# A decoder layer on one core: score tiles as one stream of 16-slot steps, and the last two batches through all experts

## The chip, the cores and the metric

The kernel runs on one core of one Trainium2 chip. The metric is the device time in microseconds. Three runs of the kernel before gave 769.44, 775.06 and 781.59 us; their median is 775.06 us.

## The reference

Eight batches of 256 tokens with 128 features pass through one decoder layer in float32, with a layer norm behind each part:

```python
x1 = layernorm(x + sparse_attention(x))     # 8 heads; each query: 64 near keys, 32 far keys by an index score
x2 = layernorm(x1 + retention(x1, ctx, ctx))  # 16 heads of 8, decay mask
out = layernorm(x2 + moe(x2))               # 8 experts 128 -> 512 -> 128, top 2 per token, relu
```

In the sparse attention each query takes 96 keys: the 64 most recent ones (near), and the 32 older ones with the best index scores (far), which have to be found by a top-k and gathered.

## The kernel before

Everything is one program per engine, written in the same order by one function, `program` (from line 425 on). It walks through steps; a step has `NS = 20` slots, and in a slot it calls the pieces of five pipelines, each of which belongs to another batch:

- **A** (`stage_a`, batch n+1 while batch n is scored): projections, index scores, top-k on VectorE (slots 5 to 11), rotation on GpSimd (A's own slots 6, 7, 9, 11), keys `kd` and queries `qall`. At A's slot 13 SyncE writes the chosen far keys to DRAM and loads them again, broadcast, as `sidx` (lines 523 to 532).
- **B** (`stage_b`, batch n): 16 score tiles of 16 queries. Tiles 0 to 3 (`T0 = 4`) are near tiles: one score matmul, maximum on VectorE, exponential on ScalarE, sum and division on VectorE, transposition and weighting on TensorE one and two slots later. Tiles 4 to 15 are far tiles: in addition VectorE makes one-hot matrices `oh` from `sidx` (lines 1605 to 1617, one for two tiles), TensorE gathers the far keys with them (line 958), VectorE multiplies them by a rotation into `gs` (line 1645), and there are 8 more score and 16 more weighting matmuls. Tiles stand in slots 0 to 15 of the step, near ones first; slots 16 to 19 hold no tile.
- **C** (`stage_c`, starts in slot 18 of the batch's own step): output projection, layer norm, retention through one PSUM bank `bC` that is used 17 times in turn, second layer norm, `x2`.
- **D** (`stage_d`, starts in slot 16 of the next step): router, counts.
- **Experts.** Batches 0, (1, 2), (3, 4) and (5, 6) form `GROUPS`. For each, `tile_list` (VectorE, lines 1789 to 1822, in slot 2) sorts the tokens by expert; GpSimd scatters them to DRAM with four indirect DMAs a batch (line 766); SyncE loads expert weights and then, when the scatter has landed, the sorted rows `xs` (lines 587 to 593). Then come 11 or 15 tiles of 128 rows with one expert each (`tile(g, k, q)`, in `TILE_SLOTS`; its first call, k = -2, transposes the rows of tile 0 on TensorE, lines 1144 to 1157, in slot 8, six slots behind the list). `collect` gathers the two results of every token with four indirect DMAs (lines 744 to 756), `summed` adds them and starts a layer norm, `normed` ends it and SyncE stores the rows.
- Batch 7 (`DENSE`) is not sorted: all 8 experts run over its 256 tokens (`dense(e)`, a unit each, lines 1206 to 1232).

The instructions of each engine run in the order written; a wait of one holds everything behind it on that engine, and a DMA's wait everything behind it on SyncE. The 15 tiles of group 3 and then the 8 dense units stand behind the last score tile. `xs`, `wt` (weights) have four buffers each, weights are asked for three tiles ahead.

## Time and profile before

| | us |
|---|---|
| three runs, median | 775.06 |
| the profiled execution | 777.96 |
| its span, first to last instruction | 776.2 |
| first to last exponential of a score tile | 51.7 to 641.5 |
| busy: TensorE matmul / VectorE / ScalarE / GpSimd | 662.9 / 474.1 / 369.4 / 273.6 |
| TensorE weight loads busy | 508.7 |
| mean granted TensorE clock, share of full | 0.846 |

The profiled execution has one span per core, here one; 1.8 us of its time lie outside the span. Matmul records overlap and their ends are modelled, so a busy TensorE is not one at its peak. The granted clock stands between 0.5 (1.2 GHz) and 1.0 (2.4 GHz) and is a mean over the stretch shown.

### The profile page before, as it was taken

The page shows a single profiled execution, that of the slowest core. Times are in us where ns is not written, and L with a number is a line of the kernel's source. Part 1 is how long each engine was busy: PE and PEld are TensorE (multiplying, and loading weights), DVE is VectorE, ACT ScalarE, POOL GpSimd, SP SyncE. Part 2 cuts the span into 40 slices and gives each one's busy share as a digit, 9 for nine tenths or more (in the row PEclk, how much of TensorE's full clock was granted, in tenths as well). Part 3 has the DMA queues.
Part 4 walks back from the last instruction along what each step waited for, and adds up shares of the span by engine and source line. Part 5 has one row for each costly group of instructions (what it writes and reads, how often), then busy time and mean ns, then how long its engine had stood idle before and what let it go on. Part 6 is the DMA issues. An engine that isn't in the chain of part 4 may idle for free.

```text
span 776.2 us, 18816 instructions
## 1 busy us (share of the span) xinstructions
PE 662.9 (85%) x6549; PEld 508.7 (66%) x6549; DVE 474.1 (61%) x1733; ACT 369.4 (48%) x1271; POOL 273.6 (35%) x451
## 2 busy tenths in 40 slices
PE   5469998998899899985998899979997998577795
PEld 4245775667467767763677677756686777366785
DVE  2628526875886587655875687568776674333324
ACT  4344435453546466524464666455454643233342
POOL 0335501821390136035910191048832001461052
PEclk9858565896789999955699999978999998669998
DMA  4080120020404420204034224231244221337751
GB/s 146 1 291 2 37 68 1 2 90 2 133 3 155 131 85 33 93 21 147 8 116 136 75 77 157 78 119 39 65 170 127 80 94 58 136 102 230 231 184 47
DMA packets 43413, 73.23 MB, mean 94 GB/s; under 512 B 7664, under 2 KB 31544, under 8 KB 42168
## 3 DMA queue, kind: packets, MB, share of 16 engines
q1 hardware_dynamic: 41528, 68.36, 27.6%
q0 software_dynamic: 1792, 3.67, 1.6%
q8 instruction: 53, 0.87, 0.5%
q14 instruction: 40, 0.33, 0.1%
HBM read 61.69 MB, written 10.32 MB: 93 GB/s over the span
## 4 chain that ended last, share of the span: by engine, by line
PE 58%; DVE 16%; issue 13%; ACT 5%; POOL 5%; DMA 1%; another core or an unknown queue 1%; DVEq 0%; SPq 0%; POOLq 0%
PE bM L813 8%; PE bG L958 7%; PE bH L1168 5%; PE bR L1185 5%; PE bM L1001 4%; PE bS L977 4%; PE bM L1006 3%; PE bC L1058 3%; PE bR L1090 3%; PE bW L813 2%; PE bC L813 2%; PE bS L974 2%; DVE sm L1708 2%; PE bC L1107 2%; PE bW L1185 2%
## 5 line engine op out<-in xcount | busy, mean ns | idle before, releaser
L1365 ACT ACTIVATE pp<-pp,nmx 128x224 f32<-128x224 f32 x96 | 46.5, 484 | 85.6 <-DVE nmx L1639 85.5
L1645 DVE TENSOR_TENSOR gs<-bG,rank_t 96x512 f32<-96x512 f32 x96 | 65.5, 682 | 17.2 <-PE bG L958 17.0
L1447 ACT ACTIVATE ht<-bH,wt 128x128 f32<-128x128 f32 x192 | 54.8, 369 | 37.8 <-PE bH L1168 37.8
L1377 ACT COPY pts<-bM 128x256 f32<-128x256 f32 x96 | 35.4, 368 | 65.1 <-PE bM L813 63.9
L713 POOL TENSOR_TENSOR r<-x,cst 128x256 f32<-128x256 f32 x8 | 5.8, 726 | 163.4 <-DVE x L1672 163.4
L1708 DVE TENSOR_TENSOR sm<-bC,cst 128x512 f32<-128x512 f32 x64 | 43.6, 682 | 32.1 <-PE bC L1107 24.2
L1168 PE MATMUL bH<-xt,wt 128*128 128x128 f32 x384 | 55.2, 290 | 8.1 <-issue 6.1
L958 PE MATMUL bG<-oh,kspl 128*96 128x512 f32 x160 | 61.9, 471 | 0.0
L1168 PEld LDWEIGHTS bH<-xt,wt 128*128 128x128 f32 x384 | 51.0, 204 | 9.6 <-issue 6.4
L813 PE MATMUL bM<-cst,ppn 128*128 128x128 f32 (+1 forms) x224 | 56.0, 322 | 1.2 <-DVE ppn L1627 1.1
L1627 DVE TENSOR_SCALAR ppn<-pp,rls 128x224 f32<-128x224 f32 (+1 forms) x128 | 48.1, 376 | 14.1 <-DVE rls L1624 0.5
L1001 PE MATMUL bM<-pts,ckw 96*32 96x64 f32 x512 | 52.5, 292 | 4.5 <-ACT ots L1385 4.5
L1639 DVE CUSTOM_DVE_ANT_0 pp<-bS,cst 128x224 f32<-128x224 f32 x96 | 36.6, 381 | 30.2 <-PE bS L977 29.0
L1185 PE MATMUL bR<-wt,ht 128*128 128x128 f32 x328 | 48.7, 295 | 3.5 <-ACT ht L1447 1.9
L1185 PEld LDWEIGHTS bR<-wt,ht 128*128 128x128 f32 x328 | 44.0, 204 | 9.5 <-ACT ht L1447 4.2
L1001 PEld LDWEIGHTS bM<-pts,ckw 96*32 96x32 f32 x512 | 19.5, 112 | 44.1 <-issue 43.5
L754 POOL DMA_INDIRECT gb<-expert_rows,slot x28 | 28.7, 1024 | 53.2 <-DMA expert_rows<-ot 46.1
L977 PE MATMUL bS<-gs,qall 96*32 96x128 f32 x768 | 43.7, 302 | 1.6 <-DVE gs L1645 0.2
L1006 PEld LDWEIGHTS bM<-pts,vgs 128*32 128x32 f32 x1536 | 44.9, 123 | 0.0
L1107 PE MATMUL bC<-qV,kS 128*128 128x512 f32 x64 | 35.7, 557 | 10.1 <-DVE sm L1708 4.8
L1006 PE MATMUL bM<-pts,vgs 128*32 128x16 f32 x1536 | 44.1, 199 | 0.0
L813 PE MATMUL bM<-cst,gs 32*128 32x32 f32 x384 | 43.6, 235 | 0.0
(288 smaller groups left out, 1638.2 us busy)
## 6 DMA issues: line engine op xcount, KB each, us to landing
wt<-in_experts SPq DMA_DIRECT2D x64, 578.0 KB
sidx<-far_slots SPq DMA_DIRECT2D x8, 1536.0 KB, 6.6
xs<-sorted_tokens SPq DMA_DIRECT2D x56, 64.0 KB, 3.7
expert_rows<-ot SPq DMA_DIRECT2D x56, 64.0 KB, 3.5
sorted_tokens<-acc SPq DMA_DIRECT2D x11, 256.0 KB, 7.9
cst<-shape_constants SPq DMA_DIRECT2D x1, 1603.5 KB, 6.3
xn<-in_x SPq DMA_DIRECT2D x8, 128.0 KB, 4.9
xr<-in_x SPq DMA_DIRECT2D x8, 128.0 KB, 3.1
```

Of the source, the lines that this page charges most:

```text
L813: return MM(dst, src, ident[lo:lo + n, lo:lo + n], is_transpose=True, start=True, stop=True)
L958: last = MM(w[0:96, :], table, oh[:, pair % 2, kt, SLOTS * (tile % 2):SLOTS * (tile % 2) + SLOTS], start=(n == 0), stop=(n == len(products ...
L977: last = MM(bS[32 * c:32 * c + 32, o + 96:o + SW], qall[0:96, p, 128 * tile + 32 * c:128 * tile + 32 * c + 32], gs[:, g % 2, 128 * c:128 * ...
L1001: last = MM(bM[32 * j:32 * j + 32, WEIGHED:WEIGHED + 64], near, pts[0:96, 0:128].rearrange("p (q a b) -> p b a q", a=4, b=2)[:, j, :, :], ...
L1006: last = MM(bM[32 * j:32 * j + 32, WEIGHED:WEIGHED + 64].rearrange("p (a q) -> p a q", a=4)[:, :, 4 * c:4 * c + 4], vgs[:, g % 2, 32 * c:3 ...
L1107: full(MM(w[:, :], kS[:, t, g, :], qV[:, g, :, :], start=True, stop=True))
L1168: last = MM(w[:, 128 * f:128 * f + 128], wt[:, t % NW, 128 * f:128 * f + 128], xt[:, t % 2, :], start=True, stop=True)
L1185: last = MM(w[:, 0:128], ht[:, t % 2, f, :], wt[:, t % NW, W2_AT + 128 * f:W2_AT + 128 * f + 128], start=(f == 0), stop=(f == 3))
L1447: last = AC(ht[:, t % 2, f, :], w[:, 128 * f:128 * f + 128], ACT.Relu, bias=wt[:, t % NW, FF + f:FF + f + 1])
L1627: TS(ppn[:, t % 2, 0:w], pp[:, t % 2, 0:w], rls[:, t % 2:t % 2 + 1], None, ALU.mult).then_inc(s_nrm.sem, 1)
L1645: TT(gs[:, g % 2, :].rearrange("p (t j) -> p t j", j=FAR), bG[0:96, :].rearrange("p (t j) -> p t j", j=FAR), rank_t[:, :].rearrange("p (o ...
L1708: free(TT(sm[:, u % 4, :].rearrange("p (v c) -> p v c", v=4), bC[:, :].rearrange("p (v c) -> p v c", v=4), C("causal").rearrange("p (o c) ...
```

## The change

A step now has 16 slots (`NS = NT`), one for each score tile, and the score tiles of all batches form one stream of 128 slots without empty ones (`stream(at_, q)`, with `at_` the slot T counted through). `ORDER` puts a near tile in slots 0, 4, 8 and 12 and far tiles between. A starts 16 slots ahead of its batch's first score slot (`START_A`) instead of 22, C at 18 slots behind it (slot 2 of the next step), D at 34. The one-hot matrices are made in the slots `HOT_AT` = -1, 1, 4, 7, 9, 12, so the first pair of a batch belongs to slot 15 of the step before.

The sorted groups are now (0, 1), (2, 3), (4, 5), with 15 tiles each (45, were 56), and batches 6 and 7 are dense: 16 units, were 8. `tile_list` stands in slot 6 of steps 3, 5 and 7 and the first row transposition (k = -2) in slot 8 of the same step. By `plan()`, `collect`, `summed` and `normed` of groups 0 and 1 stand in slots 8, 11, 12 (first batch) and 11, 14, 15 (second batch) of steps 5 and 7. In step 7 tiles stand in every slot from 8 on, and behind the last score slot (T = 127) in every slot to T = 137. The units of batch 6 stand at T = 133, 135 and 137 to 142, between the pieces of C of batch 7 (T = 130 to 145.5), those of batch 7 at T = 147 to 154, behind its router (T = 146). Tiles and units share the ring of four weight buffers (`RING`), asked for three ahead. The arithmetic of a tile or unit is not changed.

```diff
-NS = 20
-SCORES_AT = (5.5, 6, 7, 8, 9.5, 10.5, 11.5, 12.5)
-LEAD_A, LEAD_C, LEAD_D = 2, 2, 4
+NS = NT
+ORDER = (0, 4, 5, 6, 1, 7, 8, 9, 2, 10, 11, 12, 3, 13, 14, 15)
+FAR_NO = [sum(t >= T0 for t in ORDER[:s]) if ORDER[s] >= T0 else None for s in range(NT)]
+SLOT_OF = [FAR_NO.index(g) for g in range(NT - T0)]
+SLOT_OF_TILE = [ORDER.index(t) for t in range(NT)]
+HOT_AT = [SLOT_OF[2 * c] - 2 for c in range((NT - T0) // 2)]
+SCORES_AT = (6, 6.5, 7, 8, 10, 10.5, 11, 12)
...
-GROUPS = tuple((b, most_tiles(b)) for b in ((0,), (1, 2), (3, 4), (5, 6)))
-DENSE = NB - 1
-GROUP_OF = [next(g for g, (b, _) in enumerate(GROUPS) if n in b) for n in range(DENSE)]
+GROUPS = tuple((b, most_tiles(b)) for b in ((0, 1), (2, 3), (4, 5)))
+DENSE = (6, 7)
+GROUP_OF = [next(g for g, (b, _) in enumerate(GROUPS) if n in b) for n in range(DENSE[0])]
 FIRST_TILE = [sum(n for _, n in GROUPS[:g]) for g in range(len(GROUPS) + 1)]
 TILES = FIRST_TILE[-1]
-ALONE = 3
+UNITS = NE * len(DENSE)
+LAST = NB * NS
 NX, NW, NO, NG = 4, 4, 3, 2
...
-TILE_SLOTS = (0, 2, 4, 5, 8, 10, 13, 15, 17)
-LIST_SLOT, FIRST_SLOT = 2, 6
-END_SLOTS = (0, 1, 2, 3, 7, 8, 9, 9.5, 10, 11, 11.5, 12, 13, 13.5, 14, 15, 15.5, 16, 17, 17.5, 18, 19)
+TILE_SLOTS = (0, 2, 4, 6, 8, 9, 11, 13, 15)
+LIST_SLOT, FIRST_SLOT = 6, 8
+LATE_SLOTS = tuple(range(8, NS))
+UNIT_AT = tuple(LAST + k for k in (5, 7, 9, 10, 11, 12, 13, 14, 19, 20, 21, 22, 23, 24, 25, 26))
+END = LAST + 27
...
+            here = next(p for p in free if p >= NS * (batches[-1] + 2) + FIRST_SLOT)
...
+    for n in range(DENSE[0]):
+        here = ends[GROUP_OF[n]] + 2 + 3 * (n - GROUPS[GROUP_OF[n]][0][0])
+        for table, late in ((gather, 0), (first, 3), (second, 4)):
+            table[here + late] = n
...
+RING = weights_order()
+RING_TILE = [RING.index((False, t)) for t in range(TILES)]
+RING_UNIT = [RING.index((True, u)) for u in range(UNITS)]
...
+            listed = {NS * (b[-1] + 2) + LIST_SLOT: g for g, (b, _) in enumerate(GROUPS)}
+
+            def run(f, at_, start, length):
+
+                for n in range(NB):
+                    own = at_ - NS * n - start
+                    if 0 <= own < length:
+                        i = Inst(n, n % 2, n // 2)
+                        if own == 0:
+                            f(-1, i)
+                        f(own, i)
+
+            for T in range(-NS, END):
+                if T in listed:
+                    tile_list(listed[T])
+                run(stage_a, T, START_A, NS)
+                run(stage_c, T, START_C, NS)
+                run(stage_b, T + 1, 0, NS + 1)
+                if 0 <= T < LAST + 2:
+                    stream(T, 0)
+                run(stage_d, T, START_D, 4)
+                if T in TILE_AT:
+                    tile(*TILE_AT[T], 0)
+                run(stage_b, T + 1.25, 0, NS + 1)
+                if 0 <= T < LAST + 2:
+                    stream(T, 1)
+                run(stage_a, T + 0.5, START_A, NS)
+                run(stage_c, T + 0.5, START_C, NS)
+                if 0 <= T < LAST + 2:
+                    stream(T, 2)
+                if T in TILE_AT:
+                    tile(*TILE_AT[T], 1)
+                if T in UNIT_AT:
+                    dense(UNIT_AT.index(T))
+                if T in GATHER_AT:
+                    collect(GATHER_AT[T])
+                if T in SUM_AT:
+                    summed(SUM_AT[T])
+                if T in NORM_AT:
+                    normed(NORM_AT[T])
+                if T == UNIT_AT[NE] + 1:
+                    dense_end(0)
+            dense(UNITS)
+            dense_end(1)
...
-                if s in (1.25, 3.25, 5.25, 7.25, 9.25, 11.25):
-                    s = int(s)
-
-                    c = s // 2
+                s -= 1
+                if s - 0.25 in HOT_AT:
+
+                    c, p = HOT_AT.index(s - 0.25), i.par
                     if c == 0:
...
+                if q == 1 and 1 <= k + 1 < n:
+                    load_weights(RING_TILE[tile_no(g, k + 1)] + NW - 1)
```

## Rows read from the trace of the kernel before

**Rows 1.** Tile `pp`: the exponentials of all score tiles (duration ns min/median/max, first and last start).

```profile
L1365 ACT ACTIVATE pp<-pp,nmx x96: 466/482/503, 65.4 to 641.5; 128x224 f32<-128x224 f32 x96
...
L1365 ACT ACTIVATE pp<-bS,nmx x32: 323/341/402, 51.7 to 597.2; 128x96 f32<-128x96 f32 x32
```

**Rows 2.** Windows, batch steps 4 and 5, and all eight; columns in first line.

```profile
core 0: us, PE busy (x) PEld busy (x) DVE busy (x) ACT busy (x) POOL busy (x), PEclk, DMA share, GB/s
...
342.40:427.00 84.60, 73.00 (x732) 53.43 (x733) 56.53 (x212) 40.00 (x142) 34.60 (x58) 0.78 0.29 94
427.00:504.20 77.20, 72.89 (x825) 58.12 (x826) 54.01 (x199) 45.31 (x159) 22.63 (x46) 0.96 0.32 97
...
sum 589.80, PE 538.55 PEld 403.71 DVE 409.90 ACT 303.08 POOL 214.27; mean PE 67.32 PEld 50.46 DVE 51.24 ACT 37.89 POOL 26.78
```

**Rows 3.** Windows, the twelve far slots of steps 1 and 3, and of all eight.

```profile
138.90:177.80 38.90, 37.35 (x499) 26.52 (x497) 32.24 (x108) 20.45 (x70) 20.80 (x38) 0.91 0.14 46
...
283.60:326.90 43.30, 43.23 (x566) 33.76 (x565) 32.93 (x117) 26.53 (x90) 19.95 (x40) 1.00 0.24 75
...
sum 339.20, PE 332.13 PEld 246.55 DVE 255.77 ACT 180.94 POOL 159.38; mean PE 41.52 PEld 30.82 DVE 31.97 ACT 22.62 POOL 19.92
```

**Rows 4.** Timeline (start us, us) of a tile list of two batches, step 4.

```profile
347.11 0.19 DVE L1795 TENSOR_TENSOR flag<-taken,cst 128x32 f32<-128x32 f32 x1
...
348.90 1.04 POOL L766 DMA_INDIRECT sorted_tokens<-x,slot  x1 [4.73 <-DVE slot L1814]
...
350.29 0.16 DVE L1822 TENSOR_SCALAR lrow<-owner 1x16 int32<-1x16 f32 x1
...
357.91 0.97 POOL L766 DMA_INDIRECT sorted_tokens<-x,slot  x1 [0.31 <-issue]
...
361.24 1.75 SPq L562 DMA_DIRECT2D xs<-sorted_tokens  x4
361.60 0.49 DVE L1653 BATCH_NORM_STATS2 fst<-acc 128x6 f32<-128x128 f32 x2 [6.86 <-POOL acc L785]
```

**Rows 5.** Page, DMA issues: KB each, median us from issue to landing.

```profile
sidx<-far_slots SPq DMA_DIRECT2D x8, 1536.0 KB, 6.6
xs<-sorted_tokens SPq DMA_DIRECT2D x56, 64.0 KB, 3.7
expert_rows<-ot SPq DMA_DIRECT2D x56, 64.0 KB, 3.5
```

**Rows 6.** Timeline of GpSimd in step 6, after the tile list.

```profile
526.83 0.32 POOL L654 TENSOR_TENSOR ktab<-kr,ka 128x64 f32<-128x64 f32 x1 [4.89 <-ACT ka L1343]
...
543.49 1.03 POOL L754 DMA_INDIRECT gb<-expert_rows,slot  x1 [0.15 <-issue]
...
553.55 0.73 POOL L785 TENSOR_TENSOR acc<-acc,x 128x256 f32<-128x256 f32 x1
```

**Rows 7.** Timeline of TensorE, one tile in the stream (step 7).

```profile
640.95 1.16 PE L1185 MATMUL bR<-wt,ht 128*128 128x128 f32 x8
641.94 0.27 PE L813 MATMUL bR<-cst,xs 128*128 128x128 f32 x1
...
643.37 1.06 PE L1168 MATMUL bH<-xt,wt 128*128 128x128 f32 x8
```

**Rows 8.** Windows behind the last exponential, columns as in rows 2.

```profile
641.50:650.60 9.10, 9.10 (x123) 8.18 (x122) 3.49 (x21) 4.28 (x17) 0.00 (x0) 1.00 0.27 84
650.60:718.50 67.90, 45.11 (x308) 38.27 (x308) 24.64 (x91) 21.64 (x70) 25.87 (x30) 0.72 0.42 135
...
736.40:770.00 33.60, 29.86 (x194) 27.13 (x192) 11.87 (x47) 13.70 (x36) 16.03 (x18) 0.98 0.42 131
770.00:776.20 6.20, 0.26 (x2) 0.00 (x0) 2.60 (x12) 0.41 (x2) 0.00 (x0) 0.50 0.14 39
```

**Rows 9.** Timeline: far slots cast, then loaded again as `sidx`, slowest of eight.

```profile
84.44 0.24 DVE L1599 CAST jb<-ib 64x32 bf16<-64x32 uint32 x1
...
94.06 0.32 SPq L532 DMA_DIRECT2D sidx<-far_slots  x1
```

More of the change, by code:

```diff
@@ new lines, in build, with first_bank, tokens, program @@
+        LATE_FIRST = FIRST_TILE[-2] + min([GROUPS[-1][1]] + [k + 1 for at_, (g, k) in TILE_AT.items() if g == len(GROUPS) - 1 and at_ > LAST])
+        def first_bank(t):
+            return bH if t < LATE_FIRST else bS
+        def tokens(n):
+            return xn[:, 0, :, :].rearrange("p t d -> p (t d)") if n == DENSE[0] else x2T[:, :]
+        def program(stage_a, stage_b, stream, stage_c, stage_d, tile_list, tile, collect, summed, normed, dense, dense_end):
+            listed = {NS * (b[-1] + 2) + LIST_SLOT: g for g, (b, _) in enumerate(GROUPS)}
[39 more added lines that the diff above has]
+            dense_end(1)
@@ L1003, in weigh @@
                               start=True, stop=True, skip_group_check=True)
-                for c in range(4) if g >= 0 else ():
+                for c in range(4) if g is not None else ():
                     for j in range(2):
@@ L1172, in second @@
-            def second(g, k):
-                t = tile_no(g, k)
-                pe.wait_ge(t_h.sem, t_h.at(t, 1))
-                if g < ALONE:
-                    emptied_r()
-                    w = bR
-                    held["second"] = t
-                else:
-                    w = bW[t % 2]
-                    if t >= 2:
-                        pe.wait_ge(t_out.sem, t_out.at(t - 2, 1))
-                for f in range(4):
-                    last = MM(w[:, 0:128], ht[:, t % 2, f, :], wt[:, t % NW, W2_AT + 128 * f:W2_AT + 128 * f + 128],
-                              start=(f == 0), stop=(f == 3))
-                last.then_inc(t_second.sem, 1)
+            held_h = {}
@@ L1206, in dense @@
-            def dense(e):
-                if e < NE:
-                    t = TILES + e
+                if q == 0 and 0 <= k < n:
+                    t = tile_no(g, k)
+                    pe.wait_ge(t_h.sem, t_h.at(t, 1))
+                    emptied_r()
+                    held["second"] = t
+                    for f in range(4):
+                        last = MM(bR[:, 0:128], ht[:, t % 2, f, :], wt[:, RING_TILE[t] % NW, W2_AT + 128 * f:W2_AT + 128 * f + 128],
+                                  start=(f == 0), stop=(f == 3))
+                    last.then_inc(t_second.sem, 1)
@@ new lines, in tile @@
+                if q == 0 and k + 2 < n:
+                    t = tile_no(g, k + 2)
+                    pe.wait_ge(d_xs[t % NX].sem, d_xs[t % NX].at(t // NX, 16))
+                    if k < 0:
+                        emptied_r()
+                    held["flip"] = t
+                    flip(bR[:, 128:256], xs[:, t % NX, :], 128).then_inc(t_flip.sem, 1)
+                if q == 1 and 0 <= k + 1 < n:
+                    t = tile_no(g, k + 1)
+                    pe.wait_ge(t_xt.sem, t_xt.at(t, 1))
+                    r = RING_TILE[t]
+                    pe.wait_ge(d_wt[r % NW].sem, d_wt[r % NW].at(r // NW, 16))
+                    w = first_bank(t)
+                    if w is bH:
+                        emptied_h()
+                        held_h["first"] = t
+                    else:
+                        pe.wait_ge(t_h.sem, t_h.at(t - 1, 1))
+                        pe.wait_ge(s_max.sem, s_max.at(NB - 1, NS))
+                    for f in range(4):
+                        last = MM(w[:, 128 * f:128 * f + 128], wt[:, r % NW, 128 * f:128 * f + 128], xt[:, t % 2, :],
+                                  start=True, stop=True)
+                    last.then_inc(t_first.sem, 1)
@@ L1244, in normed @@
                 pass
-            program(stage_a, stage_b, stage_c, stage_d, tile_list, tile, collect, summed, normed, dense, dense_end)
+            program(stage_a, stage_b, stream, stage_c, stage_d, tile_list, tile, collect, summed, normed, dense, dense_end)
         @block.scalar
@@ L1777, in stage_d @@
                     router(i)
-                if s == 3 and i.n != DENSE:
+                if s == 2 and i.n not in DENSE:
                     dve.wait_ge(r_full.sem, r_full.at(i.n, 2))
@@ L1885, in _ @@
+            program(stage_a, stage_b, stream, stage_c, stage_d, tile_list, tile, collect, summed, normed, dense, dense_end)
             assert ov.k == own_va.per and oc.k == own_vc.per, (ov.k, oc.k)
```

552 lines of the change are left out of this document (240 added, 312 removed).

## Prediction

> **What bounds the kernel now.** I read the exponentials first, since they mark the slots: the first starts at 51.7 us, the last at 641.5 [rows 1]. So the profiled execution falls into 51.7 us of lead-in, 589.8 us in which 128 score tiles run, 134.7 us behind them, and 1.8 us outside the span (778.0 - 776.2). Then I cut the middle into eight steps at each batch's first exponential. Steps with and without tile lists differ: step 5 takes 77.2 us, step 4, which has the list, 84.6 [rows 2]. Then the twelve far slots of each step by themselves [rows 3]. What the reader is to see: in step 3 TensorE shows 43.23 of 43.30 us busy there, but VectorE also 32.9, or 76% without its gaps. Over whole steps VectorE is at 409.9/589.8 = 69.5%, in the far slots at 255.8/339.2 = 75.4%; the weight loads at 68.4% against 72.7%. The near and empty slots are thus filled less well, by about a tenth, but they are far from empty. That is all that a better mixing can win without a new pace. Last I read the part behind the last exponential [rows 8]: C of batch 7 takes 67.9 us there with TensorE idle for 22.8 of them and the clock at 0.72, for it waits for the list, the scatter and the rows of group 3.
>
> **Part 1: the stream.** I take the pace of the far slots for all work. Work of whole steps by work of far slots, times 339.2 us [rows 2, 3]: weight loads 403.71/246.55 gives 555.4, VectorE 409.90/255.77 gives 543.6, ScalarE 303.08/180.94 gives 568.2. The mean is 555.7 us against 589.8. I take the mean because the three bind in turn; the two outer values are the bounds.
> - C of batch 0 no longer begins in step 0: -3 us, an estimate from its share of a chain of 67.9 us [rows 8].
> - Tiles inside the stream: 39 before, 36 after. One costs 1.16 + 0.27 + 1.06 us of TensorE [rows 7], less where it fills gaps: step 3's far slots with six tiles take 4.4 us more than step 1's with none [rows 3], 0.73 a tile. I take 0.8: -2.4 us (between -2.2 and -7.5).
> - Three lists stay in the stream, as before. Four sums with their layer norms instead of three: +1.6 us of VectorE (bounds 0 and the 6.86 us wait of [rows 4]).
>
> **Part 2: the new wait for the sorted rows.** From the list's first operation (347.11) GpSimd issues eight scatters until 358.9, SyncE can ask for the rows at 361.24 [rows 4], and these take 3.7 us [rows 5]: 17.8 us from list to rows. Before, the first transposition stands six slots behind the list and finds them there. Now it stands two slots behind. Two slots at 555.7/128 = 4.35 us, and part of the list's own 3.3 us on VectorE (347.11 to 350.45, [rows 4]), give about 11 us, so TensorE, which runs in order, stands for about 7 us in slot 8 of steps 3, 5 and 7. Scores, weighting, A and C are queued behind it. The others work ahead by a slot's share, so I count 6 us each: +18 us. (Bounds: 0 if the slots are long enough, 3 x 11 = 33 if nothing is absorbed and the clock falls with the stall.) On the clock: step 4, with its long wait in the near slots, has 0.78, step 5 has 0.96 [rows 2], so a stall lowers it and costs more than its length. The Trainium skill (TensorE: Matmul & The Clock Gate, HAM oscillation) says the same of idle gaps: half clock is where an idle array falls back to. By that rule each stall would go to the upper bound, 11 us, which gives 15 us more; the rows do not separate clock from wait, and I keep 6.
>
> **Part 3: GpSimd behind the list.** In step 5 GpSimd has, in its order: eight scatters (to 11.8 us behind the list's start [rows 4]), A's two rotations, `collect`, the rest of A, the second `collect`, the first `summed`. In step 6 it had the same to do with one `collect` in it (from 543.49): 27.5 us from A's first operation (526.83) to the end of `summed` (554.3) [rows 6]. The second `collect`, now ahead of the sum, is four more indirect DMAs at 1.25 us each ((358.9 - 348.9)/8, [rows 4]): 11.8 + 27.5 + 5.0 = 44.3 us behind the list. The stores that the gather waits for (SyncE issues them only behind the rows, at 16 us, and they take 3.5 [rows 5]) land at 20, just covered. VectorE reaches `summed` at the end of slot 11, at 17.8 + 3.75 x 4.35 = 34 us. It waits some 10 us, as it waited 6.86 in step 4 [rows 4]. Everything else of the stream is behind it. I count +9 us, once: in step 3 there is nothing to sum, in step 7 there is no A on GpSimd (about 1 us). The waits of this kind in steps 4 and 6 go away; they are already outside the 555.7. Sum of the stream: 555.7 - 3 - 2.4 + 1.6 + 18 + 9 = 578.9 us, against 589.8.
>
> **Part 4: the far slots come just in time.** `sidx` is cast at the top of slot 12 and read in slot 15.25; before, it had ten slots more. Its load takes 6.6 us [rows 5]; cast to landing took at most 94.06 - 84.44 + 6.6 = 16.2 us [rows 9], of which part is the wait for the last one-hot of the batch before. There are 3.25 x 4.4 = 14.3 us. That one-hot is now made in slot 12.25, so I expect 10 to 12 us and cost it at nothing. The cover is those three slots; see rival 3.
>
> **Part 5: behind the last exponential.** 9.1 us to C of batch 7 stay [rows 8]. C then shares TensorE with 7 tiles and 8 units instead of 12 tiles. Before, 45.1 us busy, 12 tiles at 2.4 being 28.8, leaves 16.3 for C. Now 16.3 + 7 x 2.4 + 8 x 3.73 (29.86/8, [rows 8]) = 62.9 us busy. Of the 22.8 us idle the list's wait goes (group 2's list is in step 7), the layer norms and turns of `bC` stay: 9 us. C takes 72 us (63 to 80). Then 1 us for the router's matmul, 33.6 for the eight units of batch 7, 6.2 for the last layer norm and store [rows 8]. 121.9 us against 134.7. Group 3 with its list, 17.9 us of tiles between C and the units, is gone; eight more units are what it costs.
>
> **Sum.** 51.7 + 578.9 + 121.9 + 1.8 = 754.3 us for an execution such as the profiled one. That one is 2.9 us above the median of the runs, so I predict 752 us, 3% below 775.06.
>
> **Rivals.**
> 1. *The mixing is worth more and the waits are absorbed.* C's and A's small waits in near slots now lie beside far tiles, and engines that run ahead during a stall make it up. Without parts 2 and 3: 752 - 27 = 725. For it: VectorE's best far pace, 32.24 in 38.9 us (83%), is in step 1 [rows 3]; against it: 17.8 us of latency do not fit in two slots.
> 2. *The mixing is worth nothing.* TensorE shows 332.1 of 339.2 us busy in far slots [rows 3]; if it is really full there, the near slots' idle time was only its A and C work seen otherwise, and the steps keep their 589.8. With the waits (+27, less the 6.86 of step 4 that goes): 610; 610 + 121.9 + 53.5 - 2.9 = 782. Against it: step 1 handles its far slots in 38.9 us at 96% and step 3 in 43.3 at 99.8%, so the share hardly moves with the work and doesn't measure fullness. The Trainium skill (Perfetto Trace Analysis, Identifying the Most-Contended Engine) calls matmul busy time a poor measure and names weight loads instead; the trace agrees, with 72.7% there where matmuls show 98%.
> 3. *`sidx` comes late in every step.* Then VectorE stands in slot 15 with the whole stream behind it, seven times. Two us late, as 16.2 against 14.3 would give, makes 766. The kernel is slower than before from 3.3 us of lateness on (23/7), and by over 2% from 5.5 us on; with SyncE held by `normed` and by weight loads ahead of it, 6 us give 794. Against it: SyncE is held so only in steps 5 and 7.
>
> **How the numbers follow.** The summed case: 0.50, with its own range 738 to 768 (stream 543.6 to 568.2, C 63 to 80). Rival 1: 0.20. Rival 2: 0.20. Rival 3 and like mishaps: 0.10. The range 722 to 786 leaves out the lower third of rival 1 and rival 3. About 2% is what a measurement of this kernel tells from no change, 759.6 and 790.6 us. Faster: three quarters of the summed case and rival 1, 0.58. Same: the rest of the summed case and most of rival 2, 0.31. Slower: 0.11.
>
> **What would show it.** Part 1: steps 1, 2 and 4 take 64 to 74 us from exponential to exponential. Part 2: TensorE idle for 5 us or more at the transposition of `xs` in slot 8 of steps 3, 5 and 7, released by the DMA of `xs`. Part 3: VectorE waiting 7 us or more for `acc` in step 5. Part 4: no wait before the one-hots. Part 5: 115 to 130 us behind the last exponential. I am wrong if steps without a list still take 75 us or more, or if the one-hots wait for `sidx`.

## The result, and the profile after

The changed kernel takes 808.9 us (median of 10 runs, 805.7 to 814.9), the kernel before 777.1 us (median of 10). The ratio is 1.042 with an interval of 1.038 to 1.047: 4% slower, where I had predicted 3% faster and given "slower" a chance of 0.11. Here and below the times are medians of all executions, while the ratios leave out executions of either kernel that came out slow without any change to it.

The profiled execution of after has a span of 811.5 us; its run took 813.4 us, 4.5 above the median. First its stretches: a row for each step, cut at each batch's first exponential as in [rows 2], and the tail as last row. The columns are start and end, length, busy time of TensorE's matmuls (instructions), weight loads, VectorE, ScalarE, GpSimd, then the granted clock, the DMA share and GB/s.

```profile
49.50:100.00 50.50, 46.50 (x512) 32.23 (x512) 36.12 (x129) 27.12 (x101) 22.38 (x40) 0.87 0.17 48
100.00:168.90 68.90, 58.44 (x680) 41.68 (x677) 49.07 (x160) 34.73 (x122) 22.92 (x44) 0.90 0.19 68
168.90:238.00 69.10, 60.67 (x672) 43.55 (x672) 51.54 (x182) 35.27 (x124) 22.92 (x44) 0.85 0.09 30
238.00:318.90 80.90, 70.77 (x712) 52.51 (x711) 55.34 (x204) 39.93 (x139) 30.93 (x52) 0.79 0.24 80
318.90:404.70 85.80, 76.28 (x824) 61.45 (x825) 54.54 (x200) 45.16 (x161) 23.19 (x44) 0.88 0.30 99
404.70:509.00 104.30, 82.91 (x776) 63.09 (x777) 58.46 (x224) 42.96 (x151) 41.85 (x61) 0.74 0.23 74
509.00:594.10 85.10, 75.24 (x820) 60.45 (x819) 55.25 (x201) 44.83 (x158) 27.71 (x54) 0.88 0.31 101
594.10:681.80 87.70, 74.50 (x716) 58.13 (x717) 48.05 (x165) 32.91 (x124) 26.43 (x28) 0.73 0.28 88
681.80:811.50 129.70, 101.81 (x735) 90.65 (x733) 53.90 (x203) 48.01 (x139) 22.90 (x32) 0.90 0.37 121
```

The stream, from the first exponential to the last, takes 632.3 us. I had predicted 578.9, and before it took 589.8 [rows 1, 2]. The tail takes 129.7 us (predicted 121.9, before 134.7). So 53.4 of the 59.1 us by which this execution (813.4) lies above the sum for it (754.3) are in the stream, 7.8 in the tail, and the lead-in is 2.2 shorter. The rows say in which steps: 1 and 2 have neither sorted tiles nor a list and are in the forecast band of 64 to 74 us, but step 4, which was to be in it too, takes 85.8.

Step 4 holds nine sorted tiles and no list. From one exponential to the next its slots take 3.2 to 6.4 us, but two of them, slot 2 and slot 4, take 9.5 and 10.2. In the timeline (start, length, engine, line, operation with the tiles it writes and reads, and in brackets the idle time of the engine and what ended it) these two slots hold:

```profile
331.09 1.28 PE L1192 MATMUL bR<-wt,ht 128*128 128x128 f32 x8 [1.48 <-DVE lg L1795]
...
342.15 0.17 DVE L1770 TENSOR_TENSOR hot<-hm 128x16 bf16<-128x16 f32 x1
...
342.38 0.19 PE L1163 MATMUL bR<-hot,before 128*128 128x8 bf16 x1 [0.71 <-DVE hot L1770]
...
345.41 0.17 DVE L1805 TENSOR_TENSOR taken<-bR,cst 128x8 f32<-128x8 f32 x1
...
345.73 2.04 PE L1192 MATMUL bR<-wt,ht 128*128 128x128 f32 x8 [3.05 <-DVE taken L1805]
```

The reader is to see one bank, `bR`, used twice in one slot. In slots 2 and 4 the router (D) writes its logits and counts into `bR`, VectorE has to read them out (`lg`, `taken`), and the same slot's sorted tile then wants `bR` for its second product (line 1192). VectorE comes to `taken` only behind its share of the score chain, so TensorE, with the next score tile behind the product, stands. The page has the sum over the kernel, 27.5 us of idle time before that product. Of these 10.5 us were ended by `taken` and 6.5 by `lg`; the rest were waits for other things. In the two kernels below in which router and tile no longer meet, the same product has 13.9 and 14.0 us, 1.5 of them ended by `lg`. So some 15.5 us of idle time are the collision's own:

```profile
L1192 PE MATMUL bR<-wt,ht 128*128 128x128 f32 x360 | 59.9, 318 | 27.5 <-DVE taken L1805 10.5
...
L1202 PE MATMUL bR<-wt,ht 128*128 128x128 f32 x360 | 53.0, 293 | 13.9 <-DVE ot L1867 8.3
```

(The second row is router_one_later's page, where the line is 1202.)

Before, these stages stood in the empty slots behind a batch's last score tile, where no score tile waits. The change gave the router slots 2 to 5 of a stream that has no empty slots, and left tiles in slots 2 and 4. No sentence of my prediction looks at where D goes.

The waits that I had named are there, too:

```profile
280.13 0.47 PE L845 MATMUL bR<-cst,xs 128*128 128x128 f32 x1 [2.52 <-DMA xs<-sorted_tokens]
459.96 0.48 PE L845 MATMUL bR<-cst,xs 128*128 128x128 f32 x1 [1.31 <-DMA xs<-sorted_tokens]
...
643.89 0.47 PE L845 MATMUL bR<-cst,xs 128*128 128x128 f32 x1 [4.05 <-DMA xs<-sorted_tokens]
485.66 0.49 DVE L1673 BATCH_NORM_STATS2 fst<-acc 128x6 f32<-128x128 f32 x2 [6.77 <-POOL acc L817]
46.15 0.75 DVE L1632 TENSOR_SCALAR oh<-sidx,cst 128x1024 fp32r<-128x1024 bf16 x1 [9.51 <-DMA sidx<-far_slots]
```

The wait for the sorted rows in slot 8 of steps 3, 5 and 7 is 1.3 to 4.1 us, less than the 6 that I counted. VectorE waits 6.8 us for `acc` in step 5, as [rows 4] had it in step 4. The one long wait for `sidx` is in the lead-in, at 46.15 us; in the stream there is no other above 1.1.

### The profile page after: what moved, and what is told of

The parts are those of the page before. It is cut to its first block, busy times and chain, and to the rows that moved or that the text cites. A ratio compares the mean times of both kernels' runs of the same rounds, so it can differ in the third digit from the quotient of the medians.

```text
span 811.5 us, 18682 instructions
## 1 busy us (share of the span) xinstructions
PE 672.5 (83%) x6549; PEld 521.1 (64%) x6549; DVE 479.5 (59%) x1734; ACT 370.1 (46%) x1259; POOL 258.8 (32%) x438
## 4 chain that ended last, share of the span: by engine, by line
PE 46%; issue 19%; DVE 16%; POOL 10%; ACT 4%; DMA 4%; DVEq 0%; SPq 0%; POOLq 0%
PE bM L845 6%; PE bR L1192 5%; PE bG L990 5%; PE bH L1217 3%; PE bM L1032 3%; PE bS L1008 3%; POOL sorted_tokens L798 3%; PE bC L1087 2%; DVE gs L1656 2%; POOL gb L786 2%; PE bR L1119 2%; PE bS L1005 2%; DVE sm L1728 2%; PE bW L1250 2%; PE bM L1037 2%
## 5 line engine op out<-in xcount | busy, mean ns | idle before, releaser
L1192 PE MATMUL bR<-wt,ht 128*128 128x128 f32 x360 | 59.9, 318 | 27.5 <-DVE taken L1805 10.5
L1192 PEld LDWEIGHTS bR<-wt,ht 128*128 128x128 f32 x360 | 53.5, 223 | 35.4 <-issue 19.5
L1650 DVE CUSTOM_DVE_ANT_0 pp<-bS,cst 128x224 f32<-128x224 f32 x96 | 36.9, 384 | 55.6 <-PE bS L1008 51.7
L990 PE MATMUL bG<-oh,kspl 128*96 128x512 f32 x160 | 65.0, 492 | 3.3 <-DVE oh L1634 2.6
L845 PE MATMUL bM<-cst,ppn 128*128 128x128 f32 (+1 forms) x224 | 59.5, 341 | 1.4 <-DVE ppn L1667 1.4
L1468 ACT ACTIVATE ht<-bH,wt 128x128 f32<-128x128 f32 x152 | 43.3, 368 | 19.1 <-PE bH L1217 19.1
L1008 PE MATMUL bS<-gs,qall 96*32 96x128 f32 x768 | 47.0, 323 | 0.1
L1032 PEld LDWEIGHTS bM<-pts,ckw 96*32 96x32 f32 x512 | 22.5, 119 | 37.0 <-issue 36.5
L1217 PE MATMUL bH<-xt,wt 128*128 128x128 f32 x304 | 46.1, 302 | 0.0
L1005 PE MATMUL bS<-kd,qall 128*128 128x96 f32 x192 | 43.6, 315 | 0.7 <-ACT pp L1386 0.6
L1632 DVE TENSOR_SCALAR oh<-sidx,cst 128x1024 fp32r<-128x1024 bf16 x48 | 37.7, 785 | 10.6 <-DMA sidx<-far_slots 10.6
```

Source lines behind the costliest of these rows:

```text
L845: return MM(dst, src, ident[lo:lo + n, lo:lo + n], is_transpose=True, start=True, stop=True)
L990: last = MM(w[0:96, :], table, oh[:, pair % 2, kt, SLOTS * (g % 2):SLOTS * (g % 2) + SLOTS], start=(n == 0), stop=(n == len(products) - 1))
L1005: MM(bS[:, 0:96], q, kd[:, p, k0:k0 + 96], start=True, stop=True, skip_group_check=True)
L1008: last = MM(bS[32 * c:32 * c + 32, 96:SW], qall[0:96, p, 128 * tile + 32 * c:128 * tile + 32 * c + 32], gs[:, g % 2, 128 * c:128 * c + 128 ...
L1032: last = MM(bM[32 * j:32 * j + 32, WEIGHED:WEIGHED + 64], near, pts[0:96, 0:128].rearrange("p (q a b) -> p b a q", a=4, b=2)[:, j, :, :], ...
L1192: last = MM(bR[:, 0:128], ht[:, t % 2, f, :], wt[:, RING_TILE[t] % NW, W2_AT + 128 * f:W2_AT + 128 * f + 128], start=(f == 0), stop=(f == 3))
```

## Experiments

Each kernel is after with the edit shown, unless another base is named. "Ratio" is its time over that of the kernel before, run beside it, with a 95% interval. One per cent is 7.8 us.

**The router one slot later.** If the shared bank is the cause, moving D by one slot, so that its matmuls no longer share a slot with a tile, gives back slots 2 and 4.

```diff
-                run(stage_d, T, START_D, 4)
+                run_d(stage_d, T)      # own = T - NS*n - START_D - 1 for sorted batches
```

> The router of batches 0 to 5 starts one slot later (slots 3, 4, 5 of the step), so its logits and its counts no longer stand in a slot whose tile uses the same PSUM bank bR (tiles in 2, 4, 6). Theory S (the shared bank stops TensorE in slots 2 and 4): the step from the third to the fourth exponential and from the fifth to the sixth falls from about 10 to 5 us in steps 4 to 7, some 9 us a step; 775 to 785 us. Theory L (the tile lists and collects are what costs, the router is innocent): within 5 us of the changed kernel, 804 to 812. Theory M (mixing near and far tiles costs by itself): also 804 to 812.

Measured: 782.8 us, ratio 1.010 (1.000 to 1.021). In the windows of its trace (columns as above), steps 4 to 7:

```profile
320.00:396.10 76.10, 70.26 (x824) 55.92 (x824) 54.62 (x200) 44.40 (x160) 23.40 (x44) 1.00 0.37 112
396.10:491.90 95.80, 76.17 (x776) 57.79 (x777) 59.37 (x224) 41.82 (x152) 41.98 (x61) 0.80 0.25 80
491.90:568.90 77.00, 70.64 (x820) 56.38 (x818) 55.55 (x200) 44.14 (x158) 27.80 (x54) 0.98 0.36 111
568.90:648.80 79.90, 68.77 (x717) 53.54 (x718) 47.62 (x165) 32.73 (x125) 25.93 (x28) 0.79 0.31 97
```

They are 9.7, 8.5, 8.1 and 7.8 us shorter than in after. Steps 0 to 3, which have no tile in slots 2 and 4, agree within 1.2 us. Step 4 has the same instructions, but its matmuls are busy 70.3 us instead of 76.3 and the clock is 1.00 instead of 0.88: the two stalls cost 4.5 us themselves (3.05 and 1.48), and the rest goes with the lower clock. The collision is worth 3.2% (1.042 - 1.010, each with an interval of its own), some 25 us, and 34 us between these two profiled executions.

**The tiles moved away from the router**, the other way round:

```diff
-TILE_SLOTS = (0, 2, 4, 6, 8, 9, 11, 13, 15)
+TILE_SLOTS = (0, 1, 5, 6, 8, 9, 11, 13, 15)
```

> The router stays in slots 2, 3, 4; the tiles of these slots go to slots 1 and 5 (tile slots 0, 1, 5, 6, 8, 9, 11, 13, 15). The same conflict is taken away from the other side. S: again some 9 us less in each of steps 4 to 7, 775 to 785 us. L and M: 804 to 812.

Measured: 783.2 us, ratio 1.005 (1.000 to 1.010). Its profiled execution took 787.4 us, 4.1 above the median; steps 4 to 7 are 4.8, 9.9, 6.3 and 8.2 us shorter than in after. Two different edits give the same time and the same idle time before the product. Both also take router and tile work out of one slot, but what ended the waits was the reading of `bR` (`taken`, `lg`), and that is what both edits cure.

**The order of the tiles.** What my Part 1 rests on is the spread of the near tiles. Undone, with the collision in and then with it out:

```diff
-ORDER = (0, 4, 5, 6, 1, 7, 8, 9, 2, 10, 11, 12, 3, 13, 14, 15)
+ORDER = tuple(range(16))
```

> The stream of 16-slot steps stays, but the four near tiles of a batch stand in slots 0 to 3 again and the far ones in 4 to 15. M: the whole loss comes back with the old order, 780 us or less. S and L: the order is worth little either way; near tiles in slots 2 and 3 leave less to be held up, but the far ones stand closer; 800 to 820 us.

> This is router_one_later with the tiles of a batch in plain order, the four near ones first and then the twelve far ones, instead of one near tile in each four. It measures what spreading the near tiles is worth when the router's collision with the sorted tiles is out of the way; near_first measured it with the collision in and found nothing (1.043 against 1.042). Theory of my prediction (the mixing brings all slots to the far pace, worth some 34 us over eight steps, of which the wrong bank took the credit): 810 us or more, ratio 1.04 or more. Theory M0 (the order is worth nothing, the engines' queues smooth the slots by themselves, as rival 2 has it): 779 to 787, ratio 1.005 to 1.016.

Measured: near_first 808.8 us, ratio 1.043 (1.033 to 1.054), against 1.042 for after; near_first_later 782.7 us, ratio 1.006 (1.001 to 1.011), against 1.010 (1.000 to 1.021) for router_one_later. The order is worth nothing in either company, to within about 1%. Here are steps 1 and 4 of near_first_later, with the plain order:

```profile
96.40:164.20 67.80, 61.20 (x680) 42.99 (x681) 47.76 (x160) 35.04 (x122) 24.71 (x44) 0.85 0.20 72
317.40:392.80 75.40, 71.17 (x824) 57.12 (x824) 54.34 (x199) 44.51 (x159) 24.77 (x44) 0.98 0.36 113
```

They take 67.8 and 75.4 us, against 69.3 and 76.1 with the spread. Whatever makes the best streams below shorter than before's 589.8 us, it is not the mixture. The Trainium skill (Perfetto Trace Analysis, Optimization Strategy) says that regimes with different most-contended engines may gain by being interleaved. These two pairs show no such gain here, though the regimes differ: outside the far slots VectorE is busy for 61.5% of the time ((409.9 - 255.8)/(589.8 - 339.2)), in them for 75.4% [rows 2, 3]. The "about a tenth" of my prediction compared the far slots with whole steps, of which they are the larger part.

**The same sharing put into the kernel before.**

```diff
-TILE_SLOTS = (0, 2, 4, 5, 8, 10, 13, 15, 17)
+TILE_SLOTS = (0, 2, 4, 5, 8, 10, 13, 16, 18)
-                if s == 3 and i.n != DENSE:
+                if s == 2 and i.n != DENSE:
```

> The kernel before with the conflict put in alone: its tile slots 15 and 17 become 16 and 18, where the router's logits and counts stand, and VectorE takes the counts in slot 18 as in the changed kernel. S: each of the six steps that hold tiles there becomes 3 to 9 us longer, 795 to 825 us against 777. L and M: no change beyond 5 us, 772 to 782.

Measured: 778.6 us, ratio 0.995 (0.989 to 1.001), a miss for the theory as I had put it. The stretch of empty slots grew as expected in steps 2, 4, 5 and 6, from 12.9 to 14.1 us to 16.9 to 19.1 us, but in step 3 it fell from 15.5 to 12.2. The edit also moved a sum by one slot, and the 12.1 us slot of step 4 with its 6.86 us wait [rows 4] went away. Step 0, in which nothing was changed, is 6.5 us shorter. With all this in one kernel, it separates nothing. It hints that the bank is not harmless even where no score tile is queued behind it, but proves no price.

**The rows three slots later, the sums two slots later.** These test my Parts 2 and 3. The base is router_one_later.

```diff
-LIST_SLOT, FIRST_SLOT = 6, 8
+LIST_SLOT, FIRST_SLOT = 6, 11          # later_rows
-        for table, late in ((gather, 0), (first, 3), (second, 4)):
+        for table, late in ((gather, 0), (first, 5), (second, 6)):   # later_sums
```

(later_both has the two. In later_rows and later_both the store of batch 6 stands 2 and 4 slots later.)

> This is router_one_later with one more edit: the first tile of a group stands five slots behind its list instead of two, so that the rows have some 20 us more to arrive. The work is the same; the last group's tiles stand later, so two or three more of them run behind the last exponential. Baseline of all four kernels of this call: router_one_later, 782.8 us, ratio 1.010 to the kernel before. Theory P (as I predicted: the wait for the rows costs 6 us in each of three steps): 765 us, ratio 0.987, wait of xs gone from the trace. Theory Q (only what router_one_later's trace shows as idle before the rows' transposition, 9.2 us in two places, and of it what the tail doesn't take back): 774 to 779, ratio 0.995 to 1.005. Theory R (absorbed: the engines catch up behind the stall, so that taking it away returns nothing, and the tail grows by the tiles that move into it, 2 or 3 at 2.4 us): 783 to 790.

> This is router_one_later with the four sums and their layer norms two slots later behind their gathers (5 and 6 slots instead of 3 and 4). Two slots are some 9 us, the trace of router_one_later shows VectorE waiting 11.5 us for GpSimd's acc in two places. Theory P (the wait holds the whole stream, so each us of it is lost): 773 to 776 us, ratio 0.99 to 1.00, and the wait for acc under 3 us. Theory R (the chain behind the wait catches up, or GpSimd's later layer norm moves the wait to somewhere else): 780 to 785, ratio 1.005 to 1.015.

> This is router_one_later with both edits, the rows' three slots and the sums' two slots. As I predicted (P): 782.8 - 18 - 9 = 756 us, ratio 0.968. By the waits of its own trace (Q): 782.8 - 9 - 9 = 765, plus up to 5 for tiles that move into the tail: 765 to 770, ratio 0.98 to 0.986. If nothing of it is on the path (R): 780 to 790. If the two add up as they stand alone, the ratio is the product of the two above.

Measured: later_rows 791.1 us, ratio 1.018 (1.009 to 1.027); later_sums 771.4 us, ratio 0.996 (0.991 to 1.002); later_both 799.1 us (785.9 to 805.3, too spread for a ratio), beside 778.3 for before. later_both is above all three of its expectations: the two gains do not add up.

The sums came out as predicted: 1.4% with intervals of 1.0% and 0.5% on the two ratios, 11 us, where I had said 9. Step 5 is 84.1 us in later_sums against 95.8, and the wait for `acc`, 11.5 us in two places, is down to 2.8.

The rows did not. TensorE no longer waits for them anywhere in later_rows, and yet it is no faster than router_one_later (1.018 against 1.010, within the intervals):

```profile
240.30:322.10 81.80, 66.98 (x678) 47.42 (x678) 54.07 (x200) 37.40 (x131) 31.33 (x52) 0.79 0.18 61
322.10:404.00 81.90, 76.02 (x824) 60.04 (x824) 54.85 (x200) 44.74 (x161) 23.25 (x44) 0.92 0.32 105
...
653.60:792.00 138.40, 108.48 (x786) 97.41 (x784) 56.20 (x217) 51.57 (x153) 27.60 (x37) 0.90 0.39 127
347.00:362.00 15.00, 15.00 (x104) 11.38 (x102) 10.33 (x40) 5.89 (x24) 4.65 (x12) 0.54 0.19 55
```

In router_one_later the only wait for the rows is in step 7, 4.2 us (the 9.2 us "in two places" of my expectation count the matmul and its weight load, one wait). In later_rows it is gone, and step 7 is 79.7 us against 79.9: nothing came of it. The tail has grown by 9.3 us (138.4 against 129.1) for the tiles that moved into it. Step 4 is 5.8 us longer, and within it 15 us run at a clock of 0.54, near the lower of the two levels (1.2 GHz), with TensorE's matmuls busy throughout. What lowered it there I can't say: the 24.9 us of step 4 ahead of it have the same busy time of TensorE in later_sums, to 0.01 us, and the clock stays at 1.00 there.

**What the list costs, then.** With the collision and the sum's wait away, a step with a list still takes longer than one without: 81.7 us (step 3) and 84.1 (step 5) against 76.1 (step 4) in later_sums, though step 3 has only three or four tiles where step 4 has nine:

```profile
230.10:311.80 81.70, 67.15 (x712) 49.98 (x711) 55.85 (x204) 39.18 (x139) 31.02 (x52) 0.83 0.24 79
311.80:387.90 76.10, 70.25 (x824) 55.92 (x825) 54.70 (x200) 44.42 (x160) 23.40 (x44) 1.00 0.34 112
387.90:472.00 84.10, 72.46 (x773) 55.40 (x773) 58.77 (x216) 41.76 (x150) 42.91 (x60) 0.86 0.29 92
```

The excess is not in slot 8, where I had put it, but in slots 5 and 6: 8.5 and 11.1 us in step 3, against 4.1 and 4.9 in step 4. The timeline of later_sums in step 3, from slot 6 on:

```profile
261.27 0.95 POOL L808 DMA_INDIRECT sorted_tokens<-x,slot  x1 [0.31 <-issue]
261.55 1.45 SPq L619 DMA_DIRECT2D wt<-in_experts  x2
...
262.56 0.69 PE L855 MATMUL bM<-cst,ppn 128*128 128x128 f32 x2
...
266.31 0.95 POOL L808 DMA_INDIRECT sorted_tokens<-x,slot  x1 [0.30 <-issue]
268.81 0.37 ACT L1405 COPY pts<-bM 128x256 f32<-128x256 f32 x1 [6.20 <-remote]
...
269.66 1.11 PE L855 MATMUL bC<-cst,rqs 128*128 128x128 f32 x4 [6.21 <-ACT qT L1436]
```

ScalarE stands for 6.2 us before its copy of the transposed weights ("remote": the semaphore came, but no recorded instruction ended beside it). TensorE's transposition for it is recorded at 262.56 and over by 263.3, yet the copy starts at 268.81, when the scatters are through. VectorE has its last operation at 265.3 to 265.7; from there on TensorE, VectorE and ScalarE are all without work for 3.1 us. The same place shows 4.1 us in step 5 and 3.1 in step 7. Three kernels, with later_sums as their base, ask what does it.

```diff
-                load_weights(RING_TILE[FIRST_TILE[g]] + NW - 1)
+                load_weights(RING_TILE[FIRST_TILE[g]])
...
+                if q == 1 and -2 <= k <= -1:
+                    load_weights(RING_TILE[FIRST_TILE[g]] + k + 3)
```

is spread (one expert's weights at the list, the next with each of the first tiles),

```diff
-LIST_SLOT, FIRST_SLOT = 6, 8
+LIST_SLOT, FIRST_SLOT = 9, 11
```

is list_later, with batch 6's store four slots later, and

```diff
-                    for k in range(2):
+                    for k in range(1):
```

is half_scatter (GpSimd's scatter loop over a token's two choices).

> This is later_sums (ratio 0.996, 771.4 us) with one more edit: at the list SyncE loads one expert's weights instead of three, and the second and third load a slot or two later. In later_sums, as in all kernels of this family, slots 5 and 6 of the steps with a list take 8.5 + 11.1 us (step 3) where step 4, without one, takes 4.1 + 4.9: ScalarE stands 6.2 us before its copy of the transposed weights, released by a semaphore of TensorE that comes while three weight loads of 578 KB run beside the eight scatters. Theory B (burst: the three loads at once are what delays it): slots 5 and 6 of steps 3, 5 and 7 fall by 3 to 8 us each time, the kernel takes 750 to 763 us, ratio 0.965 to 0.985. Theory G (it is GpSimd's eight scatters, or the list itself, whatever is loaded beside): slots 5 and 6 stay at 17 to 20 us in step 3, ratio 0.990 to 1.002.

> This is later_sums with the list at slot 9 and the first tile at slot 11, instead of 6 and 8, so the list, its eight scatters and its loads run after A's first rotation on GpSimd (slot 7). Both theories have slots 5 and 6 of steps 3, 5 and 7 at 8 to 10 us then, instead of 17 to 20. Theory L (the list costs 8 to 10 us wherever it stands, since its work or its traffic does it): the excess is found again in slots 8 to 11, and the time grows by what moves into the tail, 775 to 785 us, ratio 1.00 to 1.012. Theory S (it was the place: in slot 6 the list's GpSimd work stands ahead of A's key table and rotations): the excess is gone, the waits for the rows stay, 755 to 768 us, ratio 0.97 to 0.99.

> This is later_sums, but GpSimd scatters only the rows of each token's first choice: four indirect DMAs behind each list instead of eight (12 in all instead of 24). The rows of the second choices are left as they were, so part of the experts' work runs on stale rows; every other operation is there. later_sums: ratio 0.996, 771.4 us; slots 5 and 6 take 8.5 + 11.1 us in step 3 and 8.6 + 9.0 in step 5; TensorE waits 8.4 us for the rows in two places. Theory G (the scatters are what holds the stream in the list's slots and, through the rows, in slot 8): four of them are 5 us less each time, in three steps: 756 to 762 us, ratio 0.973 to 0.982, slots 5 and 6 down by 3 to 5 us. Theory B (the weight loads behind the list do it): slots 5 and 6 as before, only the wait for the rows falls, 764 to 770, ratio 0.985 to 0.993.

Measured: spread 769.4 us, ratio 0.994 (0.989 to 0.999); list_later 792.5 us, ratio 1.028 (1.021 to 1.035); half_scatter 766.1 us, ratio 0.983 (0.974 to 0.992). By the time of the whole kernel spread falls to its theory G, half_scatter's 766.1 us to its theory B with the ratio between the two, and list_later is above both of its own. The slots say more, and do not agree with that in all.

- half_scatter, which leaves the second choices' rows stale, is 1.35% below later_sums, 10 us for twelve scatters fewer; with the intervals of both ratios, anything from 2 to 18 us. Steps 3, 5 and 7 give back 5.7, 3.8 and 3.6 us (76.0, 80.3 and 78.7). Slots 5 and 6 take 14.1 us in step 3 and again in step 5 (19.6 and 17.6 in later_sums). Theory G had these two slots down by 3 to 5 us, theory B unchanged; they fell by 5.5 and 3.5. GpSimd's scatters are on the path, at 3.6 to 5.7 us per four, and ScalarE's unexplained wait at the list is gone.
- spread (its profiled execution took 778.5 us, 9.1 above the median) brings slots 5 and 6 to 16.1 us in step 3 and 12.2 in step 5, and ScalarE's unexplained wait from 13.4 us in three places to 4.9 in two. But TensorE then waits longer for the rows (5.5 us in two steps, 3.8 in one before; the 12.5 and 8.4 of my expectations count each wait twice, for matmul and weight load), and of the time 0.3% remains, less than the intervals can tell. The weight loads have a part in it; the gain seems to run into the next wait.
- list_later has slots 5 and 6 of step 3 at 6.6 and 5.1 us, and the step still takes 80.4: slots 8 to 12 are 7.4 us longer. In step 3 the list costs what it costs wherever it stands, as theory L had it, though the time of the whole kernel is beyond that theory's 785 us. The kernel is 3.1% slower than later_sums, the largest part in step 5 (89.3 against 84.1) and a tail of 144.2 us against 131.2.

**What all traces have in common.** ScalarE's waits of this unexplained kind ("remote") can be counted over all 14 traces of this case. There are 45 of more than 2 us, and in every one of them GpSimd is issuing indirect DMAs, scatters or the gathers of `collect`, which take 8% of the spans. SyncE's loads are not needed for it. In later_rows, step 5, no DMA of SyncE is issued, and seven gathers follow each other:

```profile
466.44 1.94 PE L1129 MATMUL bR<-sm,cnm 128*32 128x128 f32 x32
...
472.57 0.95 POOL L796 DMA_INDIRECT gb<-expert_rows,slot  x1 [0.30 <-issue]
473.60 0.27 ACT L1442 COPY rT<-bR 128x128 f32<-128x128 f32 x1 [6.41 <-remote]
```

The matmuls that this copy waits for are recorded as over at 468.4, 5.2 us before it starts. This may also be why later_rows and later_both keep steps 5 of 94.7 and 93.9 us, though neither has a wait for `acc`: the wait sits at the gathers instead. That is an argument from the traces; no kernel tested it.

**Spread loads and one slot for the rows.** The base is spread.

```diff
-LIST_SLOT, FIRST_SLOT = 6, 8
+LIST_SLOT, FIRST_SLOT = 6, 9
```

Batch 6's store stands two slots later, as in later_rows.

> This is spread (ratio 0.994) with the first tile of a group one slot later, in slot 9 instead of 8. In spread TensorE waits 12.5 us for the rows in four places, more than the 8.4 us in two places of later_sums, so what the spread loads gave in slots 5 and 6 was lost in slot 8. Theory A (additive: one slot more, some 4.5 us each time, takes most of the wait away, the tail grows by one tile, 2.4 us): 759 to 765 us, ratio 0.978 to 0.986, which would beat both kernels. Theory R (no gain can be had by moving the tiles, as later_rows showed: what is given back in the stream is lost in the tail or to a lower clock): 768 to 780, ratio 0.990 to 1.005.

Measured: 767.7 us, ratio 0.987 (0.982 to 0.993), between the two theories. It is faster than after by 5%, and than before by 1.3%, less than the 2% that I had set as the least change to speak of. From spread (0.994) and later_sums (0.996) the intervals do not clearly part it. Its steps with a list:

```profile
238.40:317.20 78.80, 69.14 (x695) 50.27 (x695) 55.73 (x202) 38.23 (x136) 30.84 (x52) 0.78 0.21 73
395.10:480.30 85.20, 74.75 (x802) 57.08 (x803) 59.29 (x213) 41.57 (x150) 38.43 (x55) 0.86 0.28 91
554.80:630.10 75.30, 66.21 (x716) 52.01 (x717) 43.77 (x152) 32.25 (x120) 21.77 (x23) 0.84 0.32 105
630.10:760.80 130.70, 102.03 (x752) 91.97 (x750) 55.42 (x220) 49.85 (x147) 26.99 (x37) 0.91 0.39 124
```

Steps 3 and 7 are 2.9 and 7.0 us shorter than in later_sums, step 5 is 1.1 longer, and the tail has not grown (130.7 against 131.2). TensorE no longer waits for the rows, so one slot is enough for them; three, in later_rows, filled the tail.

## Why the prediction was wrong, step by step

**The step that failed: the change part by part lacked the router.** Of every stage that the change moves, my text asks what A, C, the list, the gathers and the sums do in their new slots. It never asks it of D, whose new place is in `START_D` and whose bank is `bR`. Before, the rows had shown D only in slots in which nothing waits. Its price is 25 us by the ratios (router_one_later) and 34 us between profiled executions, of the 59.1 us of the miss. Of the 25 us that router_one_later's profiled execution (779.7) still lies above the sum, the tail has 7 and the sum's wait 3. The lists have 9, and some 8 are a slower pace; these two are worked out below, with an estimate for step 7. The lead-in gives 2 back. No rival holds the router's part. The Trainium skill has the rule (Perfetto Trace Analysis, Matmuls): independent groups of matmuls should rotate through different PSUM banks, so that one is emptied while the next is filled. The trace agrees, with 3.05 us before one product and some 15.5 over the kernel. Held against the new table of slots, that rule would have found the fault.

**Part 1, the stream: wrong by its own test and in its reason; its size near, in part by luck.** I had written that I am wrong if steps without a list still take 75 us or more. Steps 1 and 2 do not, with 66 to 70 us. But step 4 takes 76.1 us in router_one_later and later_sums, at a clock of 1.00, and step 6 takes 77.0 and 76.0; step 5 of the kernel before, with as many tiles and no list, took 77.2. And the two near_first kernels show that the mixing has no part in it. By size: 555.7 - 3 - 2.4 + 1.6 = 551.9 us without waits. In later_sums, where the collision and the sum's wait are gone, the stream is 581.1 us (630.3 - 49.2). The lists' excess of 27 us, below, leaves 554. But that profiled execution took 763.4 us, 8.0 below its median; router_one_later's, 3.1 below its own, leaves 599.1 - 11.7 - 27 = 560. Steps 1 to 6 took 464.2 us before and take 470.0 in router_one_later. What became shorter is step 0, from 70.0 to 49.3 us, with 57 matmuls fewer and a clock of 0.87 instead of 0.65, and step 7, which took tiles over, gives it back (55.6 to 79.9). A tile costs (76.1 - 67.8)/9 = 0.9 us in later_sums (steps 4 and 2); I had 0.8.

**Part 2, the wait for the rows: mechanism half right, size too small.** The wait in slot 8 exists, at 1.3 to 4.1 us. It is small, it seems, because the stream has already been held in slots 5 and 6 by the same list: where these take longer, in step 3 of router_one_later (19.6 us, in after 14.1), there is no wait left in slot 8. My sum had no term for that: it took its pace from far slots, in which before no list stands, and put the three lists at nothing. The whole excess of a list step is what counts: step 3 without a list would be some 71 us (67.8 and three or four tiles), so 10.7 in step 3, 84.1 - 76.1 = 8.0 in step 5, and, taking 8 for step 7 as an estimate, about 27 us against my 18. The clock has a part in it: 0.83 and 0.86 in these steps, 1.00 in step 4 between them. The Trainium skill (TensorE: Matmul & The Clock Gate, HAM oscillation), which I had weighed there, holds that idle gaps send the array back to half clock. By it I had 11 us for each stall. Of the two measured, 10.7 is near that, and 8.0 is nearer to the 6 that I kept; no run separates clock from wait.

**Part 3, the sum behind GpSimd: right.** I had 9 us; later_sums gave 11, by moving the wait away (step 5: 95.8 to 84.1 us).

**Part 4, `sidx` at no cost: right.** The only long wait for it is ahead of the stream.

**Part 5, the tail: C mis-sized.** Behind the last exponential TensorE comes to the router's matmul of batch 7 like this:

```profile
771.42 1.02 PE L1156 MATMUL bR<-gateT,x2T 128*128 128x8 f32 x4 [0.46 <-ACT x2T L1447]
...
690.80:765.00 74.20, 61.32 (x437) 54.18 (x437) 28.33 (x87) 28.26 (x78) 13.63 (x20) 0.89 0.46 148
775.00:811.50 36.50, 29.59 (x203) 27.49 (x201) 16.98 (x72) 13.80 (x36) 1.57 (x2) 0.97 0.33 109
```

From 681.8 + 9.1 us C takes 80.5 us to 771.4, where I had 72 and an upper bound of 80; what follows takes 40.1, where I had 40.8. In the 74.2 us of the second row TensorE has 61.3 us of matmuls, close to my 62.9. It is idle for 13 us there and for most of the 6 behind it, where I counted 9 us. The size of the work was right, the waits between C's parts were not.

**The rivals.** Rival 2 named the right fact, that the mixing is worth nothing. Its 782 us are what the kernel takes without the collision (782.8 and 783.2), while my 752 are not reached by any of them. That is luck in part: its stream of 610 us is measured at 599.1 there, and its tail of 121.9 at 129.1. Rival 1, that the waits are absorbed, is out for the sum and for the list as a whole; the row wait that was left in step 7 returned nothing when it went. Rival 3 was the only one with times over 2% slower, and it named the wrong place. The range's upper end of 786 us holds every kernel without the collision but later_rows, list_later and later_both; it did not hold the one that was to be predicted.

**What stays open.** Why TensorE's semaphore reaches ScalarE up to 5.6 us behind the recorded end of the transposition is not settled; the matmul's recorded end is itself modelled. Halving the scatters and spreading the loads each shorten it, and all 45 long waits stand beside indirect DMAs of GpSimd, so it goes with these; which resource they share the traces do not show. Nor is it settled why later_both and list_later lose more than their tails, nor what lowers the clock to 0.54 in step 4 of later_rows.

## What to carry to other kernels

When a schedule is squeezed until no slot is empty, list for every stage that moves which bank it writes and who reads it out, and see what else wants that bank in the same slot: the empty slots may have been what hid the wait. A wait on an engine that works in order costs its own length and then the slow clock behind it, here about twice the idle time seen at the instruction (4.5 us of idle time, 9.7 us of step 4). And where a wait is given more room, look at the wait just ahead of it and at the tail first: room for the sums was worth 11 us. Three slots for the rows were worth nothing, and less than nothing on top of the sums' two (later_both 799.1 us, later_sums 771.4). One slot together with spread loads made the fastest kernel that does all the work, by less than the intervals can part from its neighbours.

## What the runs showed of the hardware that I had not expected

- Stalls of 4.5 us together in two slots of a step go with a granted clock of 0.88 over the step, against 1.00 with the same work unstalled, and with 6.0 us more of matmul time (76.28 against 70.26; after and router_one_later).
- Within one step the granted clock can stand at 0.54 for 15 us while the matmuls are busy throughout (later_rows, 347 to 362 us), and at 1.00 at the same place of another kernel (later_sums) with the same work ahead of it.
- A ScalarE copy started 5.6 us after the recorded end of the transposition that it waits for, three engines without work for 3.1 us of it, beside eight scatters 1.26 us apart and three weight loads of 578 KB (later_sums). Half the scatters, or one load at a time, shortened it. All 45 such waits over 2 us in 14 traces fall into GpSimd's indirect DMAs, some of them with no load of SyncE beside them.
- Steps 0 to 2 have the same code in router_one_later, later_sums and half_scatter and take 188.6, 180.8 and 194.4 us in the profiled executions: up to 14 us, 1.8% of the kernel, that no edit explains. A difference of that size between the totals of two single traces means nothing here. Single steps can agree better: step 4 takes 76.1 us in all three.
